# Angles wrapped ahead of the first bias, second masks built by GpSimd, v's norms one stage earlier

### What is the reference?

```python
qkv = query @ W_qkv.T + b_qkv                      # q, k, v: 8 heads x 16
norm = sqrt(sum(x * x, axis=-1)); normed = x / maximum(norm, 1e-12)
state = normed * exp(1j * phases)                  # for q, k and v
for depth in range(3):                             # q and k only
    theta, phi = gates[depth, :7, 0], gates[depth, :7, 1]
    s1, s2 = state[:, :, :-1], state[:, :, 1:]
    ctrl = abs(s1) ** 2
    rot = cos(theta / 2) * s2 + sin(theta / 2) * exp(1j * phi) * conj(s2)
    state[:, :, :-1] = ctrl * rot + (1 - ctrl) * s2
...
coh = exp(1j * angle(sum(v_encoded, axis=heads)))  # v is normed too
# scores, softmax over heads, weighted v, times coh, output projection, residual, layer norm,
# then the second layer: attention, two of eight experts by gate, layer norm
```

### Which lines change?

In VectorE's list the wraps and the clamp of the angles stand ahead of the first bias, and the maximum and the difference of the logits behind it. The guard of the second half stands ahead of the first half's product, and the gains' coefficients behind it. ScalarE computes Sin ahead of the first squares, the second Ln ahead of the first-factor squares, and Ln and Exp of v's norms in the third chunk of the first depth instead of behind the first step of the second. GpSimd makes `spin` and `gained` of the second depth (VectorE did), and norms v before it copies the top heads. v's norms and sums go to steps 0 and 4 of VectorE's list (2 and 5 before). The fill of `idle` is cut in two, and three warming matmuls stand where five stood.

```diff
-        V_NORMS, V_SUMS = 2, 5
+        V_NORMS, V_SUMS = 0, 4
-        WARM = (5, 0, 6, 0, 3, 2, 7, 0, 6, 12, 0, 2, 1)
+        WARM = (3, 0, 6, 0, 3, 2, 7, 0, 6, 12, 0, 2, 1)
@@ gpsimd
+            pool.wait_ge(s_trig, 1)
+            pool.wait_ge(d_masks, 16)
+            spins(nc.gpsimd, 1)
+            pool.wait_ge(s_gains, 1)
+            gains(nc.gpsimd, 1)
             pool.wait_ge(s_vb, 1)
-            pool.wait_ge(s_r, 2)
             nc.gpsimd.tensor_tensor(vsq[:], vb[:], vb[:], ALU.mult).then_inc(s_vsq, 1)
-            pool.wait_ge(s_gained, 1)
             spins(nc.gpsimd, 2)
             gains(nc.gpsimd, 2)
+            pool.wait_ge(s_vinv, 1)
+            nc.gpsimd.tensor_tensor(vh, vh, vn[:]..., ALU.mult).then_inc(s_vn, 1)
+            pool.wait_ge(s_vn, 1)
...
-            pool.wait_ge(s_vinv, 1)
-            nc.gpsimd.tensor_tensor(vh, vh, vn[:]..., ALU.mult).then_inc(s_vn, 1)
@@ tensor
             for _ in range(FETCH_PAD):
                 nc.tensor.matmul(ps[0:BLK, 7, 0:1], idle[:, 0:BLK], idle[:, 0:1], start=True, stop=True)
+            pe.wait_ge(s_warm, 2)
             warm(WARM[0], 7)
@@ scalar
+            act.wait_ge(s_ang, 1)
+            nc.scalar.activation(trig[:], ang[:], ACT.Sin).then_inc(s_trig, 1)
             act.wait_ge(s_raw, 1)
             nc.scalar.activation(sq0[:, 4:8, :], raw[:, 4:8, :], ACT.Square).then_inc(s_sq, 1)
-            act.wait_ge(s_ang, 1)
-            nc.scalar.activation(trig[:], ang[:], ACT.Sin).then_inc(s_trig, 1)
...
+            logarithms(0, 1)
             inverse_norms(0, 1)
+            logarithms(1, 0)
             first_squares(0)
             inverse_norms(1, 0)
...
             for c in range(1, N_CHUNK):
                 first_factors(c)
+                if c == 2:
+                    act.wait_ge(s_vss, 1)
+                    nc.scalar.activation(vn[:], vn[:], ACT.Ln).then_inc(s_act, 1)
+                    act.wait_ge(s_act, 3)
+                    nc.scalar.activation(vn[:], vn[:], ACT.Exp, scale=-0.5).then_inc(s_vinv, 1)
                 squared(N_CHUNK + c - 1)
...
-                if step == N_CHUNK:
-                    (the same four lines)
@@ vector
-            nc.vector.memset(idle[:], 0.0).then_inc(s_warm, 1)
+            nc.vector.memset(idle[:, 0:P], 0.0).then_inc(s_warm, 1)
+            nc.vector.memset(idle[:, P:], 0.0).then_inc(s_warm, 1)
...
-            then(nc.vector.tensor_reduce(sup_sum[:, 0:1], e("logits"), AX, ALU.max))
-            nc.vector.tensor_scalar(sup[:], e("logits"), sup_sum[:, 0:1], None, ALU.subtract).then_inc(s_supin, 1)
-            biased(0, 1)
             for part in (TWO_PI_1, TWO_PI_2, TWO_PI_3):
                 then(nc.vector.scalar_tensor_tensor(out=ang[:], in0=turns[:], scalar=-part, in1=ang[:], ...))
             nc.vector.tensor_scalar(ang[:], ang[:], PI_BELOW, -PI_BELOW, ALU.min, ALU.max).then_inc(s_ang, 1)
+            biased(0, 1)
+            then(nc.vector.tensor_reduce(sup_sum[:, 0:1], e("logits"), AX, ALU.max))
+            nc.vector.tensor_scalar(sup[:], e("logits"), sup_sum[:, 0:1], None, ALU.subtract).then_inc(s_supin, 1)
             biased(1, 0)
...
             first_spins(slice(3, 7))
+            guarded_norms(1, 0)
+            normed(0, 1)
             (cos_m1, gain, gain_of: as before)
-            normed(0, 1)
-            guarded_norms(1, 0)
             first_spins(slice(0, 3))
...
                 if step == 0:
                     top()
-                    spins(nc.vector, 1)
-                if step == 1:
-                    gains(nc.vector, 1)
```

More of the change, by code:

```diff
@@ L442, in _ @@
             nc.gpsimd.memset(Qblk[:], 0.0).then_inc(s_clear_q, 1)
+            pool.wait_ge(s_trig, 1)
[3 more added lines that the diff above has]
+            gains(nc.gpsimd, 1)
             pool.wait_ge(s_vb, 1)
-            pool.wait_ge(s_r, 2)
             nc.gpsimd.tensor_tensor(vsq[:], vb[:], vb[:], ALU.mult).then_inc(s_vsq, 1)
-            pool.wait_ge(s_gained, 1)
             spins(nc.gpsimd, 2)
             gains(nc.gpsimd, 2)
+            pool.wait_ge(s_vinv, 1)
+            vh = vb[:].rearrange("p t (h d) -> p (t h) d", d=QD)
+            nc.gpsimd.tensor_tensor(vh, vh, vn[:].unsqueeze(2).to_broadcast([P, NT * QH, QD]), ALU.mult).then_inc(s_vn, 1)
+            pool.wait_ge(s_vn, 1)
             def other(r):
@@ L463, in _ @@
                 pool.wait_ge(s_top_last, half + 1)
-            pool.wait_ge(s_vinv, 1)
-            vh = vb[:].rearrange("p t (h d) -> p (t h) d", d=QD)
-            nc.gpsimd.tensor_tensor(vh, vh, vn[:].unsqueeze(2).to_broadcast([P, NT * QH, QD]), ALU.mult).then_inc(s_vn, 1)
             pool.wait_ge(s_clear_q, 1)
@@ L980, in _, with logarithms @@
             nc.scalar.activation(first_sin[:], eps[:], ACT.Sin)
+            act.wait_ge(s_ang, 1)
+            nc.scalar.activation(trig[:], ang[:], ACT.Sin).then_inc(s_trig, 1)
             act.wait_ge(s_raw, 1)
             nc.scalar.activation(sq0[:, 4:8, :], raw[:, 4:8, :], ACT.Square).then_inc(s_sq, 1)
-            act.wait_ge(s_ang, 1)
-            nc.scalar.activation(trig[:], ang[:], ACT.Sin).then_inc(s_trig, 1)
             act.wait_ge(s_supin, 1)
             nc.scalar.activation(sup[:], sup[:], ACT.Exp).then_inc(s_supexp, 1)
-            def inverse_norms(k, half):
+            def logarithms(k, half):
                 act.wait_ge(s_ssmax, k + 1)
@@ L992, in inverse_norms @@
                 nc.scalar.activation(inv[:, i, :], inv[:, i, :], ACT.Ln).then_inc(s_act, 1)
+            def inverse_norms(k, half):
+                i = slice(4 * half, 4 * (half + 1))
                 act.wait_ge(s_act, k + 1)
```

### Where does the old version spend its time?

The page is one execution under the profiler, slowest core; times in us unless marked ns, Lnnn a source line. Parts: engine busy times, 40 slices in busy tenths (PEclk is TensorE's granted clock), DMA queues, the critical chain, the costliest instruction groups (busy, mean ns, idle before and its releaser), DMA issues.

```text
span 151.9 us, 4548 instructions; the slowest of 8 cores (150.1 to 151.9 us)
## 1 busy us (share of the span) xinstructions
PE 120.9 (80%) x1604; PEld 81.3 (54%) x1614; DVE 84.4 (56%) x223; ACT 82.9 (55%) x171; POOL 43.9 (29%) x76
## 2 busy tenths in 40 slices
PE   5957676968088379798998999998767989999970
PEld 5526662728065346364653344433233879999970
DVE  1489787981547861727693677772131465333353
ACT  3066697781333671254578877789312654555551
POOL 7200247667990029197112111210010000000000
PEclk9999999999857755999999999999987999999997
DMA  3942930345100002003149910000000000000001
GB/s 105 227 136 41 365 153 2 39 58 162 28 4 4 4 2 63 0 0 107 53 141 290 311 50 0 4 0 0 0 6 0 0 0 4 2 0 0 0 2 35
DMA packets 8703, 9.11 MB, mean 60 GB/s; under 512 B 4618, under 2 KB 7306, under 8 KB 8170
## 3 DMA queue, kind: packets, MB, share of 16 engines
q1 hardware_dynamic: 8538, 8.71, 19.7%
q10 hardware_dynamic: 144, 0.13, 0.3%
HBM read 7.85 MB, written 0.98 MB: 58 GB/s over the span
## 4 chain that ended last, share of the span: by engine, by line
PE 58%; ACT 16%; issue 13%; DVE 10%; DVEq 1%; ACTq 0%
PE ps L965 8%; PE ps L950 8%; PE ps L800 5%; PE ps L537 5%; PE ps L785 5%; PE ps L758 4%; PE ps L668 4%; PE ps L844 2%; ACT M L1029 2%; PE ps L570 2%; PE ps L707 2%; ACT probs L1172 2%; ACT M L1020 1%; PE ps L683 1%; PE ps L542 1%
## 5 line engine op out<-in xcount | busy, mean ns | idle before, releaser
L1489 DVE TENSOR_REDUCE neg_max<-ps 128x2 f32<-128x1024 f32 x16 | 19.2, 1222 | 7.3 <-PE ps L758 6.6
L1172 ACT ACTIVATE probs<-ps 128x512 f32<-128x512 f32 x32 | 18.5, 596 | 4.0 <-PE ps L785 3.0
L1198 ACT ACTIVATE Z<-ps,late_sb 128x256 f32<-128x256 f32 x32 | 13.1, 475 | 10.9 <-PE ps L950 10.7
L965 PEld LDWEIGHTS ps<-w_sb,Z 128*128 128x128 f32 x128 | 15.3, 192 | 1.2 <-issue 0.9
L965 PE MATMUL ps<-w_sb,Z 128*128 128x128 f32 x128 | 15.5, 276 | 0.5 <-ACT Z L1198 0.5
L950 PE MATMUL ps<-M,w_sb 128*128 128x256 f32 x64 | 15.1, 381 | 0.0
L537 PE MATMUL ps<-idle 128*128 128x512 bf16 x37 | 13.6, 514 | 1.7 <-issue 1.6
L1585 DVE SCALAR_TENSOR_TENSOR sq<-ps,weight,sq 128x128 f32<-128x128 f32 x16 | 5.5, 350 | 13.2 <-PE ps L965 13.2
L785 PE MATMUL ps<-Qs,states 128*128 128x256 bf16 x64 | 11.8, 274 | 0.9 <-ACT Qs L1160 0.3
L950 PEld LDWEIGHTS ps<-M,w_sb 128*128 128x128 f32 x64 | 11.6, 191 | 1.3
L800 PE MATMUL ps<-probs,Qblk 128*32 128x256 f32 x128 | 10.0, 390 | 0.0
(11 more groups left out here) (218 smaller groups left out, 234.5 us busy)
## 6 DMA issues: line engine op xcount, KB each, us to landing
w_sb<-w SPq DMA_DIRECT2D x4, 1024.0 KB, 8.6
states<-k_scratch SPq DMA_DIRECT2D x2, 288.0 KB
Z<-b SPq DMA_DIRECT2D x1, 512.0 KB, 5.2
k_scratch<-U SPq DMA_DIRECT2D x3, 128.0 KB
Qs<-q_scratch SPq DMA_DIRECT2D x2, 144.0 KB
late_sb<-late SPq DMA_DIRECT2D x1, 283.0 KB, 5.0
xT_sb<-xT SPq DMA_DIRECT2D x1, 256.0 KB, 3.2
x<-x_rows SPq DMA_DIRECT2D x1, 256.0 KB, 4.1
```

Of the source, the lines that this page charges most:

```text
L965: mm = nc.tensor.matmul(ps[:, down_banks(x)[q], 0:P], hidden[:, x % 2, f, q * P:(q + 1) * P], w2[:, x, f, :], start=f == 0, stop=f == FF_B ...
L1172: nc.scalar.activation(probs[:, g % 2, k, j:j + 2, :].rearrange("p j t -> p (j t)"), ps[:, TILE_BANKS[k % 2], :], ACT.Exp).then_inc(s_prob ...
L1198: nc.scalar.activation(hidden[:, x % 2, f, :], ps[:, bank, c:c + OWN], ACT.Gelu_apprx_tanh, bias=late[:, n:n + 1]).then_inc(s_gelu, 1)
L1489: nc.vector.tensor_reduce(neg_max[:, p % 2, j * NQ:(j + 1) * NQ], ps[:, 2 * (u % 2):2 * (u % 2) + 2, :], AX, ALU.max, negate=True).then_in ...
```

### What were the times without the change?

| what | value |
|---|---|
| median of 3 runs | 153.67 us (153.19 to 153.73) |
| the profiled execution's own time | 153.84 us |
| its span on the slowest core (4) | 151.9 us; the other cores 150.1 to 151.5 |
| busy shares of the span | PE 80%, DVE 56%, ACT 55%, POOL 29% |
| projection of q and k on PE (L550), start | 6.11 us, right behind the warming matmuls (L537) |
| `turns` rounded on DVE (L1232), start | 6.21 us, then L1233 and L1234 from 6.52 us |
| first matmul of the scores (L668), start | 34.59 us |
| Ln and Exp of v's norms on ACT, start and time | 23.87 us for 0.21, 24.17 us for 0.23 |
| last step of the first softmax on DVE (L1388) | 41.87 us for 1.04 |
| Ln of the first amplitudes on ACT (L1081), start | 44.28 us |

### What was expected?

Between 6 and 34 us a chain through all engines, not TensorE's busy time, was taken as the bound. Gains of 0.3 to 0.65 us at the first score and 0.2 us in the scores, about 0.7 us, gave 153.0 us (152.0 to 154.1).

### Faster or slower?

New time over old: 1.0064, so slower.

The changed kernel is slower: 154.53 us median of 20 executions (before 153.48 of 20 beside it), a ratio of 1.0064 with a 95% interval of 1.0047 to 1.0081. The shown profile has its own time of 153.91 us and a span of 152.0 us on core 0, against 151.9 before. These two spans hide the difference, because one execution is one draw.

| kernel | slowest core's span, mean of executions | mean of all cores | cores at or over 152.0 us |
|---|---|---|---|
| before | 151.62 us | 150.69 us | 2% of 176 |
| after | 152.59 us | 151.35 us | 26% of 156 |

What follows compares the result with a forecast made beforehand.

Steps and rivals of the forecast that it cites:

- The chain up to the second product: VectorE's chain to the second product at 15.81 us: second bias 0.6 us earlier, second product 0.65 us earlier.
- The second case: Logits' difference waits beside GpSimd's spins, about 8.1 to 9.3 us: second bias gains nothing, only 0.3 us is left.
- The first bias: Start of VectorE's first bias, before at 7.55 us: held by the clamp near 7.7 us, 0.15 us later.
- The gates: Stretch up to the first score at 34.59 us: 0.3 to 0.65 us gained there, carried from the second product.
- TensorE's wait for the gains: In the second depth: TensorE no longer waits 0.96 us for VectorE's gains, but ScalarE then leads.
- The stop in the scores: TensorE's 3.9 us stop in the scores, taken as waiting on its own instructions: earlier v transfers and load gain 0.2 us.
- The forecast's way to a slower kernel: Longer or later TensorE stop and GpSimd's products holding up VectorE: 1.5 us, 154.5 us; slower by over 0.5% had chance 0.14.
- The shorter warming: Fewer warming matmuls at the start: buys nothing at the first bias, which the clamp holds; no size given.

### Why was the prediction wrong?

The main cause of the measured outcome is a stop of VectorE near 110 us, ahead of the reciprocal before the last normalisation, and what it did to TensorE's clock. It grew the reciprocal's idle time from 0.66 to 1.01 us on every core. Behind it the clock is at its lower level longer on some cores, and twelve warming matmuls (on an unused tile, only to keep TensorE busy) stand on the path. The stop alone, put into the kernel before by an unused fill of 0.38 us, made it slower by the ratio 1.0062 (1.0027 to 1.0096), as much as the change did (1.0064, 1.0047 to 1.0081). That the two agree so closely is luck: the change also gained in the gates and lost by its shorter warming, and these two about cancel.

**The chain up to the second product.** The forecast was a second bias 0.6 us earlier if GpSimd's new product didn't disturb the logits' difference, and 0.3 us of gain in all if it did. The second case came: the difference took 1.09 us beside GpSimd, the second bias came 1.85 us behind the first (1.79 before), and the second product 7.86 us behind it (8.26 before), a gain of 0.4 us counted from the first bias. The later first bias used it up: the second product started at 16.29 us in the mean of the cores, against 16.30 before.

**The first bias.** Forecast 0.15 us later. In the profiles it is 0.3 us later in the mean of the cores, and the latest is 1.0 us later (9.18 against 8.20 us). It now follows the landing of the early constants, which came at 4.4 to 6.0 us by core, while the projection had held it at 8.2 us or before. I had read the landing of one core (4.54 us) as that of all. This is a smaller cause: the wraps moved first in the kernel before, alone, gave 0.9999 (0.9976 to 1.0021).

**The gates.** Forecast 0.3 to 0.65 us at the first score, all of it from the chain up to the second product. 0.34 us came in the mean, inside the range, but by luck: none of it was there at the second product, and all of it came behind, where TensorE's wait for the gains went from 0.96 to 0 us. From first bias to first score the time fell from 27.04 to about 26.35 us. The latest first score of the eight cores was 0.53 us later (35.81 against 35.28 us). That the gain is real shows with one fill and five warming matmuls: there the mean core took 150.25 us, 0.44 us less than before, though the time itself can't be told from before (1.0011, 0.9985 to 1.0037).

**The stop in the scores.** Forecast 0.2 us. It ran 1.4 to 3.9 us before and 1.3 to 2.7 us after, by core, so it can't be told from the spread. The forecast's way to a slower kernel, 154.5 us by a longer stop here and by GpSimd's products on VectorE, names almost the measured 154.53 us, but not what happened: this stop got no longer, and GpSimd's product held one short operation by 0.86 us, which the rest of the chain made good.

**The step that failed.** The sum ended at the scores: all that followed was taken as a constant added behind them, which moves with its start. It isn't. The cut of the fill had no term in the sum, and the two warming matmuls fewer were put at nothing. At the first score the mean core was 0.34 us ahead. At the last exponentials of the second attention it was 0 to 0.23 us ahead, by which of two profiles of the kernel before is taken, and at the first activation of the experts 0.26 to 0.70 us behind. The stretch between these two took, by the length of the clock's fall and in us:

```
                                               no fall       one fall       fall of double length
kernel before (two profiled executions)        12.28-12.31   13.14-13.40    none seen
changed, five warming matmuls and one fill     none seen     13.25-13.54    none seen
changed, with one fill                         12.42         13.28-13.54    none seen
changed                                        12.64         13.46-13.76    none in this profile
changed, with five warming matmuls             none seen     13.5-13.8      15.03-15.10
changed, first bias ahead of the wraps         12.65         13.76-13.77    15.03-15.04
before, with a stop of 0.38 us                 none seen     13.43-13.75    14.98-15.09
```

The stop itself costs 0.35 us. A fall costs 0.8 to 1.1 us more, since it stretches the warming matmuls from 2.75 to 3.7 us or more and they then hold the next transposes. A fall of double length costs 1.3 us on top (5.0 to 5.3 us for the same matmuls). It stood on 9 of the 32 cores profiled with a stop of 0.35 us or more ahead of the reciprocal, and on none of the 40 profiled without it. With eight cores the slowest decides: at or over 152.0 us were 2% of the cores before and 26% after. That the changed kernel's own slow cores have the double fall is inferred: its one profiled execution holds none, but the kernel with the same stop and five warming matmuls, with 22% such cores, shows it on two of eight.

**What brought the stop.** The fill of `idle`, the tile that the warming matmuls read, was cut in two, which puts one instruction more into VectorE's list, 109 us earlier. With one fill the reciprocal came at 0.67 us and a stop of about 0.15 us stood one instruction later; with two it came at 1.01 us, whatever the warming. Restoring the fill alone gave 1.0024 (0.9990 to 1.0058), restoring the five warming matmuls alone 1.0031 (0.9992 to 1.0069), both 1.0011 (0.9985 to 1.0037). Not the length of VectorE's list but the place in it goes with the stop: ahead of this reciprocal the traces hold 316 instructions of VectorE before (waits included), 315 as changed (two products went to GpSimd, one fill came) and 314 with one fill. The cut also puts one wait more into TensorE's list, which no run separates from the fill.

The traces hold a sign of what the stop is. An 8 KB load of instructions, on DMA queue 14, starts near this reciprocal on all eight cores: 0.06 us ahead of its start to 0.27 us behind it before (two profiles), 0.65 to 0.96 us behind it as changed, and 1.03 to 1.33 us with one fill, in both kernels that have it. So the load moves with VectorE's list as the stop does. As changed, the stop ends 0.65 us or more ahead of the load. A stop as far ahead of the load in the kernel before would end about 0.4 to 0.7 us ahead of the reciprocal, by estimate from these figures, where VectorE waits 0.66 us for TensorE anyway. The Trainium skill, page "Runtime: NRT & Kernel Launch", section "Instruction fetch mechanics", says that an engine's instructions are refilled in blocks, at a mostly hidden cost per block; that such a boundary makes this stop fits the loads, but no run shows it.

**The shorter warming.** This is a second cause. Two warming matmuls fewer at the start cost the mean core 0.3 us (changed kernel against the same with five) to 0.5 us (one fill in both), where the stop cost it 0.6 to 0.8 us by the same comparisons. 0.15 us of it is seen: from VectorE's last product of the second depth to the first score it is 7.07 to 7.11 us with three matmuls ahead (6.90 on one core of sixteen) and 6.91 to 7.01 with five. The rest stays open.

### What carries over to other kernels?

A gain at the head of a long kernel isn't an offset: check the later stretches where TensorE goes quiet, by core, for the clock's level and for warming matmuls that stand on the path when they run at half speed. When eight cores set one time, look at how every core's start would move, not only at the slowest core of one execution. An instruction added or taken away anywhere shifts the list behind it, and its price can fall 100 us later, so split such an edit off and time it alone.

### What did the runs show of the hardware?

A stop of 0.35 us in VectorE turned into about 1.65 us (0.35 and 1.3) on 9 of the 32 cores profiled with such a stop. The granted clock's falls in that stretch came in two sizes only: they lost 1.7 or 3.4 us of full clock. Around their start TensorE had been idle 0.76, 0.79 and 0.73 us between short transposes and products (core 0 before), or 0.77, 1.14 and 0.73 us with the stop (core 0 as changed). These pauses alone don't decide it: with the same three, core 7 of the same execution had no fall at all. The Trainium skill, page "TensorE: Matmul & The Clock Gate", section "What's actually happening", says that the clock has two levels and that recent activity sets the level; by that rule, the trace agrees on the levels, with 0.50 and 1.00.

GpSimd held VectorE up in two forms: a product of VectorE with both inputs in SBUF took 1.68 us instead of 0.69 beside GpSimd's product, and a four-element difference took 1.09 us instead of 0.23.
